# Tables of steps for the engines of a five-stage pipeline, laid out anew

**Profile.** How to read it: one execution, slowest core, us unless ns; L and a number is a source line. 1 busy time by engine, 2 the same in 40 slices (tenths; PEclk the granted TensorE clock), 3 DMA queues, 4 the chain that set the end, 5 groups by cost and what they waited for, 6 DMA issues and landing times. The chain is left out here.

```text
span 1122.5 us, 23331 instructions
## 1 busy us (share of the span) xinstructions
PE 902.4 (80%) x7952; PEld 598.9 (53%) x7952; DVE 797.9 (71%) x2141; ACT 562.0 (50%) x1436; POOL 609.5 (54%) x500
## 2 busy tenths in 40 slices
PE   3678899989899999898899998774529999999400
PEld 1345555655555556565556565543317888888300
DVE  4347788798888888878988887634126777777275
ACT  0234454454463554545545545523218888888235
POOL 0124157476575584565755845634422666666685
PEclk8899999899999999899999998956559999999855
DMA  9961101101101011011011010100011233332185
GB/s 201 173 76 32 36 11 49 47 19 47 40 26 47 17 39 54 12 47 44 21 47 37 26 50 1 64 9 3 9 36 53 87 99 98 103 107 69 42 287 162
DMA packets 48466, 68.20 MB, mean 61 GB/s; under 512 B 6390, under 2 KB 31296, under 8 KB 48288
## 3 DMA queue, kind: packets, MB, share of 16 engines
q1 hardware_dynamic: 31776, 48.40, 17.6%
q0 software_dynamic: 8192, 14.97, 4.1%
q10 hardware_dynamic: 8448, 4.20, 1.2%
HBM read 31.49 MB, written 38.01 MB: 62 GB/s over the span
## 5 line engine op out<-in xcount | busy, mean ns | idle before, releaser
L482 POOL DMA_INDIRECT parts<-tile_out,tile_dest x128 | 137.3, 1073 | 95.6 <-issue 64.7
L1383 POOL DMA_INDIRECT slots_in<-x_rows,slot_scatter x128 | 139.5, 1090 | 50.2 <-issue 50.2
L1334 POOL TENSOR_TENSOR ln_rstd<-ln_var,powers 128x4 f32<-128x4 f32 x48 | 47.7, 1004 | 192.5 <-DVE ln_var L1233 180.8
L1340 POOL TENSOR_TENSOR mixed<-mixed,x_in 128x512 f32<-128x512 f32 x80 | 93.9, 1190 | 67.2 <-DVE mixed L1096 67.0
L436 DVE TENSOR_TENSOR act_low<-act_h,act_high 128x512 fp32r<-128x512 f32 x128 | 85.4, 688 | 54.3 <-ACT act_high L386 54.3
L1136 DVE COPY_PREDICATED att<-mask,wkv_banks 128x512 f32<-128x512 uint32 x112 | 81.0, 723 | 27.8 <-PE wkv_banks L757 27.1
L1334 POOL TENSOR_TENSOR rc<-rc_sq,powers 128x32 f32<-128x32 f32 x16 | 87.3, 5458 | 22.9 <-DVE rc_sq L1190 22.9
L757 PEld LDWEIGHTS wkv_banks<-recep,key 64*64 64x64 f32 x3072 | 56.9, 139 | 71.4 <-issue 69.7
L757 PE MATMUL wkv_banks<-recep,key 64*64 64x64 f32 x3072 | 69.1, 229 | 20.9 <-DVE key L1126 15.5
L386 ACT CAST act_high<-act_h 128x512 fp32r<-128x512 f32 x128 | 76.0, 623 | 0.0
L715 PE MATMUL mix<-lora,lora_bz 128*128 128x512 f32 x128 | 67.1, 628 | 1.2 <-ACT lora L898 1.2
(11 more groups left out here) (270 smaller groups left out, 2562.9 us busy)
## 6 DMA issues: line engine op xcount, KB each, us to landing
slots_in<-empty_slot SPq DMA_DIRECT2D x8, 1040.0 KB, 22.6
tile_in<-slots_in SPq DMA_DIRECT2D x32, 260.0 KB, 2.7
parts<-no_output SPq DMA_DIRECT2D x16, 512.0 KB, 3.6
part_in<-parts SPq DMA_DIRECT2D x16, 512.0 KB, 4.5
expert_par<-experts SPq DMA_DIRECT2D x8, 514.5 KB, 4.4
x_in<-x_t SPq DMA_DIRECT2D x16, 256.0 KB, 2.7
x_res<-x_t SPq DMA_DIRECT2D x16, 256.0 KB, 2.8
out_dram<-y_out ACTq DMA_DIRECT2D x16, 256.0 KB, 2.9
```

The source lines that it names most:

```text
L482: nc.gpsimd.indirect_dma_start(parts, bass.IndirectOffsetOnAxis(ap=tile_dest[:, u, r:r + 1], axis=0), tile_out[:, b, r, :], None, bounds_c ...
L1334: return g.tensor_tensor(out, in_, powers[:, which, 0:n], ALU.pow)
L1340: g.tensor_tensor(mixed[:, f, :], mixed[:, f, :], x_in[:, 1:T + 1], ALU.add).then_inc(sem["mixed_ready"], 1)
L1383: g.indirect_dma_start(slots_in, bass.IndirectOffsetOnAxis(ap=slot_scatter[:, n * SUB + c:n * SUB + c + 1], axis=0), x3_rows[:, n, c, :], ...
```

**Timings so far.**

- median of three runs: 1116.61 us (1114.16 to 1117.16)
- the profiled execution: 1124.32 us, span 1122.5 us
- TensorE matmul busy: 902.4 us (80%)
- VectorE, ScalarE, GpSimd busy: 797.9, 562.0, 609.5 us
- stretch from 0 to 50 us: TensorE 24.23, VectorE 20.80, ScalarE 7.83, GpSimd 5.46 us busy
- stretch from 300 to 450 us: TensorE 141.35, VectorE 127.38, ScalarE 75.16, GpSimd 93.25 us busy; clock 0.97
- stretch from 450 to 600 us: TensorE 137.10, VectorE 126.69, ScalarE 76.44, GpSimd 95.07 us busy; clock 0.97
- one execution in a turn (timeline from 400 us): power 128x32 on GpSimd 5.46 us; VectorE steps with no sum of GpSimd beside them: 128x512 0.69 us, 128x32 0.19 us; the eight matmuls of GRU 6 together 0.96 us
- stretch from 750 to 850 us: TensorE 48.29, VectorE 30.96, ScalarE 28.02, GpSimd 37.68 us busy; clock 0.59

**Task.**

```python
x = L0_attn_x                                   # (16, 512, 128)
x = _layernorm(x + _L0_attn_ref(x, ...))        # RWKV-6: token shift, five low-rank mixes, decayed linear attention
x = _layernorm(x + _L0_ffn_ref(x, ...))         # router with prototypes, 8 experts of 32, top 2
x = _layernorm(x + _L1_attn_ref(x, ...))        # minGRU: gates and a scan over the tokens
x = _layernorm(x + _L1_ffn_ref(x, ...))         # router, 8 experts of 512, top 2, capacity 2048, scatter and gather
...
# RWKV-6, one head:  y = r @ (S + u*kv);  S = exp(-exp(w))*S + kv
# minGRU:            h_t = (1-z_t)*h_{t-1} + z_t*g(t_t)
# router:            rank = cumsum(sel) - sel; keep = rank < cap; buf[e, rank] = token
```

**Change tried.** The five tables of order are laid out anew. On TensorE and VectorE the loop's boundary is moved to another step, with the lags counted from there, and some neighbours change places: on TensorE GRU 4 comes behind MIX 7 and FFN 5 instead of ahead of them, and GRU 6 comes ahead of WKV 10. On GpSimd the sums MIX 4, MIX 5 and MIX 6 stand around FFN 2 and ahead of GRU 5; before, MIX 5 and MIX 6 came behind GRU 5 and FFN 5. The DMA queue of SyncE loads a row's x_in at lag 1, and issues x_res and the clearing steps at lag 3. What the steps do is not changed:

```diff
@@ -578,33 +578,33 @@
         T_SQ, T_VAR, T_ROWS, T_GATED, T_O, T_VAR1, T_X1 = 12, 13, 18, 19, 20, 21, 21
         MIX, WKV, FFN, GRU, PICK = range(5)
         SP_ORDER = (
-            (MIX, 0, 0), (WKV, 7, 1), (MIX, 2, 0),
+            (WKV, 7, 3), (MIX, 0, 1), (MIX, 2, 3),
         )
         PE_ORDER = (
-            (FFN, 9, 4), (MIX, 16, 2), (FFN, 10, 4), (WKV, 1, 2), (WKV, 18, 3), (FFN, 11, 4), (WKV, 2, 2),
-            (WKV, 20, 3), (FFN, 12, 4), (MIX, 2, 1), (FFN, 13, 4), (WKV, 3, 2), (GRU, 0, 4), (WKV, 21, 3),
-            (WKV, 4, 2), (GRU, 1, 4), (MIX, 3, 1), (FFN, 0, 3), (WKV, 5, 2), (MIX, 4, 1), (FFN, 1, 3),
-            (FFN, 3, 3), (WKV, 6, 2), (MIX, 5, 1), (MIX, 6, 1), (GRU, 4, 4), (FFN, 5, 3), (WKV, 7, 2),
-            (MIX, 7, 1), (WKV, 8, 2), (WKV, 9, 2), (MIX, 8, 1), (WKV, 10, 2), (GRU, 6, 4), (MIX, 9, 1),
-            (MIX, 11, 1), (MIX, 13, 1), (WKV, 0, 1), (GRU, 9, 4),
+            (WKV, 20, 2), (FFN, 11, 3), (WKV, 2, 1), (FFN, 12, 3), (MIX, 2, 0), (FFN, 13, 3), (WKV, 3, 1),
+            (MIX, 3, 0), (WKV, 21, 2), (GRU, 0, 3), (WKV, 4, 1), (FFN, 0, 2), (GRU, 1, 3), (WKV, 5, 1),
+            (FFN, 1, 2), (MIX, 4, 0), (MIX, 5, 0), (WKV, 6, 1), (MIX, 6, 0), (FFN, 3, 2), (WKV, 7, 1),
+            (MIX, 7, 0), (FFN, 5, 2), (GRU, 4, 3), (WKV, 8, 1), (WKV, 9, 1), (MIX, 8, 0), (GRU, 6, 3),
+            (WKV, 10, 1), (MIX, 9, 0), (MIX, 11, 0), (MIX, 13, 0), (GRU, 9, 3), (WKV, 0, 0), (FFN, 9, 2),
+            (WKV, 18, 1), (MIX, 16, 0), (FFN, 10, 2), (WKV, 1, 0),
         )
         ACT_ORDER = (
-            (MIX, 14, 2), (FFN, 9, 4), (WKV, 19, 3), (MIX, 16, 2), (FFN, 11, 4), (WKV, 20, 3), (GRU, 0, 4),
-            (MIX, 2, 1), (WKV, 21, 3), (GRU, 1, 4), (FFN, 0, 3), (FFN, 1, 3), (FFN, 4, 3), (WKV, 7, 2),
-            (GRU, 4, 4), (WKV, 8, 2), (FFN, 6, 3), (GRU, 6, 4), (MIX, 8, 1), (WKV, 12, 2), (MIX, 10, 1),
-            (MIX, 12, 1), (MIX, 13, 1), (PICK, 1, 4),
+            (MIX, 12, 1), (MIX, 13, 1), (PICK, 1, 4), (FFN, 9, 3), (WKV, 19, 2), (MIX, 14, 1), (MIX, 16, 1),
+            (WKV, 20, 2), (FFN, 11, 3), (MIX, 2, 0), (WKV, 21, 2), (GRU, 0, 3), (FFN, 0, 2), (GRU, 1, 3),
+            (FFN, 1, 2), (FFN, 4, 2), (WKV, 7, 1), (GRU, 4, 3), (WKV, 8, 1), (FFN, 6, 2), (GRU, 6, 3),
+            (MIX, 8, 0), (WKV, 12, 1), (MIX, 10, 0),
         )
         DVE_ORDER = (
-            (WKV, 2, 2), (FFN, 12, 4), (WKV, 21, 3), (FFN, 13, 4), (WKV, 3, 2), (WKV, 4, 2), (MIX, 3, 1),
-            (GRU, 1, 4), (GRU, 2, 4), (WKV, 5, 2), (FFN, 1, 3), (MIX, 4, 1), (GRU, 3, 4), (FFN, 2, 3),
-            (WKV, 6, 2), (MIX, 5, 1), (WKV, 7, 2), (MIX, 6, 1), (GRU, 5, 4), (MIX, 7, 1), (FFN, 4, 3),
-            (WKV, 9, 2), (FFN, 6, 3), (GRU, 7, 4), (PICK, 0, 4), (WKV, 13, 2), (FFN, 8, 3), (MIX, 0, 0),
-            (WKV, 18, 2), (WKV, 0, 1), (FFN, 10, 3), (FFN, 11, 3), (WKV, 1, 1), (GRU, 11, 4), (GRU, 12, 4),
-            (WKV, 19, 2), (MIX, 1, 0), (MIX, 20, 1),
+            (FFN, 6, 3), (PICK, 0, 4), (WKV, 13, 2), (FFN, 8, 3), (WKV, 18, 2), (GRU, 11, 4), (WKV, 0, 1),
+            (FFN, 10, 3), (WKV, 19, 2), (FFN, 11, 3), (GRU, 12, 4), (MIX, 0, 0), (WKV, 1, 1), (MIX, 1, 0),
+            (WKV, 21, 2), (FFN, 12, 3), (WKV, 2, 1), (MIX, 20, 1), (FFN, 13, 3), (WKV, 3, 1), (MIX, 3, 0),
+            (WKV, 4, 1), (WKV, 5, 1), (FFN, 1, 2), (GRU, 1, 3), (MIX, 4, 0), (FFN, 2, 2), (MIX, 5, 0),
+            (WKV, 6, 1), (GRU, 2, 3), (GRU, 3, 3), (WKV, 7, 1), (MIX, 6, 0), (MIX, 7, 0), (GRU, 5, 3),
+            (FFN, 4, 2), (WKV, 9, 1), (GRU, 7, 3),
         )
         POOL_ORDER = (
-            (GRU, 5, 4), (FFN, 5, 3), (MIX, 5, 1), (GRU, 10, 4), (MIX, 6, 1), (MIX, 7, 1), (MIX, 8, 1),
-            (WKV, 13, 2), (FFN, 12, 3), (WKV, 21, 2), (GRU, 16, 4), (MIX, 4, 0), (FFN, 2, 2),
+            (WKV, 21, 2), (FFN, 12, 3), (GRU, 16, 4), (MIX, 4, 0), (MIX, 5, 0), (FFN, 2, 2), (MIX, 6, 0),
+            (GRU, 5, 3), (FFN, 5, 2), (MIX, 7, 0), (GRU, 10, 3), (WKV, 13, 1), (MIX, 8, 0),
         )
 
         FILL = 5
```

**After the run.** Change in run time: -0.87%.

The kernel took 1106.89 us (median, 1104.66 to 1107.08) against 1116.61 us before, a ratio of 0.9913 (95% interval 0.9893 to 0.9932): 9.7 us or 0.9% faster. The profiled execution of the kernel before took 1124.32 us, 7.7 us over its median, and that of the change 1107.08 us, so the two traces differ by more (17.2 us) than the medians do.

The account below looks back on a forecast made before the run. TensorE was taken to bound the pipelined turn of 43.9 us. Gains of 15 to 20 us over 15 turns plus 7 us at the start, less a few for returning waits, gave about 19 us: 1098 us, range 1076 to 1120.

Parts of the forecast that it names:

- the forecast's sum: Whole kernel: 15 to 20 us over 15 turns plus 7 us at the start, 22 to 27; about 19 us after deductions.
- The term for the gap before WKV 10: TensorE, pipelined turns: GRU 6, about 1 us, moves into the wait for VectorE's state, 1.4 us a turn.
- The term for VectorE's steps beside GpSimd's sums: Pipelined turns: sums move beside PSUM-reading steps; about 2 to 3 us of VectorE's turn back, only what TensorE awaits counts.
- the stalls of 1.2 and 0.8 us that the forecast had read: VectorE beside GpSimd sums: gru_y 1.86 us against some 0.69 alone, a 128x32 addition 0.97 against 0.2.
- The start: VectorE at 30 to 41 us: stands 11.6 us for row 1's x_in; some 7 us should go.
- The clearing: Slot clearing issued two turns later, behind the next rows' loads; a scatter might wait for it, a few us taken off.
- The way to the other side: Pipelined turns: late GRU 4 makes GRU 6 delay WKV 10 over 1 us a turn; about 1128 us; slower chance 0.16.

**Why the prediction was right in its direction and half as large.**

The forecast was 1098 us (1076 to 1120), faster; 1106.89 us was measured. The sign and the range held. The gain was half of what was forecast, and most of it came from turns that the forecast's sum did not contain: that the total stayed in the range is in part luck.

**Where the 9.7 us came from.** The sum put 15 to 20 us into the full turns of the pipelined part, 1.0 to 1.3 us in each. That term failed: by the traces the twelve full turns took 531.2 us before and 529.0 us after, 0.2 us a turn. At the high clock the turn is 0.4 us shorter (43.8 to 43.4 us), and at a lower clock it is mostly longer (43.9 to 44.8 us). The main cause of the measured gain is the way the pipelined part runs out. From the thirteenth of sixteen rows (counted at the start of its gru_y, the GRU's output) to the end of the kernel it took 451.8 us before and 442.9 us after. The three last turns fell from 134.1 to 123.0 us, nearly all of it in the first two of them, and what follows them grew from 317.7 to 319.9 us. This is no accident of one trace: the six kernels with the old tables or with one part of them changed took 450.8 to 456.9 us from there to the end, the five with the new tables or with one part put back or cut 442.8 to 449.4 us. The prediction didn't look at those turns at all. Which reordering shortens them is not shown; that the length of each row's own chain of steps counts once the engines are less full is a reading, not a result.

The loads are a second part, as far as the runs show: with SyncE's table of the change alone the kernel took 5 us less (2 to 8). How much of that is in the whole change stays open. In the five kernels with all the new tables or all but one move of them the first gru_y came at 133.4 to 138.3 us, no earlier than in kernels with the old loads (130.3 to 146.3 us), and the new tables with the old loads were not tried. The parts don't add up to 9.7 us.

**Which moves shorten the last turns is open.** The o product (WKV 20 and 21, the end of a row's attention) stands ahead of the expert sum (FFN 11 and 12) in the new tables. With it put back behind, 4.3 of the 8.9 us were lost and the kernel took 1146.5 us; with that pair turned round in the old tables nothing was won there. Alone in the old tables, GRU 6 ahead of WKV 10 left that stretch at 451.9 us, and GpSimd's table left it at 455.1 us. The other way round, the last turn but one stayed at 39.0 to 40.0 us in the new tables with GpSimd's sums put back, with GRU 6 put back and with the o product put back; it was 44.3 to 45.7 us in all kernels made from the old tables. One wait goes with it: in that turn TensorE waits 2.0 us for VectorE's key scaling before the change, and no such wait is in the trace after it. That the router's power (128x32 on GpSimd) starts ahead of gru_y in the new tables fits too. Neither was tried.

**The term for the gap before WKV 10 (1.4 us a turn, filled by GRU 6): the wait went, the time didn't.** It fell to 0.15 us. But with this swap alone in the kernel before, the kernel took 1116.94 us, a ratio of 0.9994: the matmul of the receptance then waited 1.4 us a turn for GpSimd's sum. In the kernel of the change the swap is a condition and not a gain. With it put back the kernel took 1152.6 us, 45.7 us more: the new VectorE table reads GRU 6's logits early and stands still for 1.9 us when they are late, TensorE had 1.3 us a turn more outside its busy time, and the rest of the longer turn came with a lower clock (0.93).

**The term for VectorE's steps beside GpSimd's sums: 1.8 us a turn came back, of 2 to 3 forecast, and one new stall took its worth.** gru_y and scores, the two steps that had been read as slowed by a sum beside them, lost theirs as forecast. But with two sums now ahead of the router's power, rc_sq, a step of 0.18 us on VectorE in the router's norm, stands 2.04 us beside them, and VectorE's key scaling behind it makes TensorE wait for 2.3 us. With those two sums cut to 8 columns the kernel took 1078.2 us, 28.7 us less. The prediction had counted the stalls that go and had not laid the new GpSimd table beside the new VectorE table to see which step meets the sums next. The same cut in the kernel before changed nothing in all (1.0012), although gru_y fell to 0.68 us there too: turns at a clock of 1.00 took 43.0 instead of 43.8 us, and every second turn ran at 0.93 and took 45.9 us. So the stalls of 1.2 and 0.8 us that the forecast had read were worth at most 0.8 us a turn in the old tables, and the clock took that back.

**The start: 7 us forecast, 5 us measured with the loads alone.** VectorE's stand before the second row's x_in was 4.1 us with the loads alone and 11.6 us in the trace that the forecast was read from, but 5.8 to 9.1 us in four other kernels with the old loads: the one trace that was read stood out. In the kernel of the change VectorE doesn't wait for that load, and waits 7.1 us for TensorE instead. The clearing, now 16.6 us of queue time behind the third row's load, held up nothing that the trace shows.

**The way to the other side didn't come.** It had GRU 4 later and GRU 6 not ready in time. GRU 4 is later, but the small power of its variance starts 0.25 us after ln_var, with no other work of GpSimd in front of it, and GRU 6 runs right behind its neighbour.

**What the sum lacked altogether is the clock.** In one kernel, the kernel before with the two sums cut, turns of the same work took 42.94 us at a granted clock of 1.00 and 45.86 us at 0.93. What a lower clock costs depends on what the turn waits for: in the kernel before, turns at 0.96 took 43.95 us and turns at 1.00 43.78 us, so waits took up most of the loss (TensorE had 2.6 us outside its busy time in the one and 3.9 us in the other); in the kernel after they took 44.8 us at 0.96 against 43.4 us at 0.99. With the rc_sq stall gone the clock stayed at 1.00 and a turn at 41.6 us. But less waiting and a higher clock don't always go together: with the o product put back behind the expert sum, TensorE stood 6.5 us a turn outside its busy time, and nine of twelve turns ran at 1.00. A stall is thus not worth its own length: those of VectorE beside the sums came to nothing in the old tables, and the wait of 1.8 us behind rc_sq cost 2.5 us a turn in the new ones.

**What to carry to other kernels.**

When the steps of several engines are laid out anew, read the worth of each removed stall from who waits behind it and not from its length, compare turns at a like clock, and lay the new orders side by side to see which small step now meets the long one. A part of a new order can be worthless or harmful without the rest: tried alone in the old tables, the loads gave -5 us, GRU 6 ahead of WKV 10 gave 0, the o product ahead of the expert sum +94 and GpSimd's table +96 us. Where a pipeline of sixteen rows fills and drains, look at those turns by themselves; here the last ones carried what the full turns didn't.

**What the runs showed of the hardware.**

In the kernel of the change VectorE stood behind both of two sums that GpSimd ran back to back: rc_sq began 0.17 us after the first sum and ended at 304.33 us, when the second had ended at 304.28 us. A step can thus lose more than one instruction of the other engine. A VectorE step of PSUM and dx (mixed, L1096) took 0.74 us with no sum near it, and two of them took 1.40 us together (from 309.58 us) beside a sum that ran from 309.85 to 310.94 us. The page "SBUF — State Buffer" of the Trainium skill (section "Who interferes with whom") has it that VectorE and GpSimd share a second pair of ports as an exclusive lock, which steps with two SBUF inputs and some copies and scalar steps take; the trace agrees with 2.04 against 0.18 us for a scalar step. The same section says that whoever issues first has the pair for the whole instruction; in a turn of the kernel before gru_y started 0.19 us ahead of the sum by the trace and still took 1.86 instead of 0.69 us, and the measurement decides.

The granted clock fell to its lower level of 1.2 GHz in the midst of a part in which TensorE was busy for over 90% of the time. In the long turn of the kernel before, slices of 4 us, columns as above:

```profile
456.00:460.00 4.00, 2.71 (x24) 1.82 (x23) 3.13 (x12) 2.84 (x8) 3.67 (x4) 1.00 0.00 0
460.00:464.00 4.00, 3.55 (x18) 2.24 (x18) 3.80 (x8) 3.27 (x19) 3.92 (x5) 1.00 0.00 0
464.00:468.00 4.00, 2.79 (x43) 2.01 (x43) 3.53 (x16) 2.72 (x6) 1.13 (x2) 1.00 0.23 66
468.00:472.00 4.00, 4.00 (x18) 2.27 (x18) 2.86 (x10) 0.59 (x1) 1.65 (x1) 0.70 0.00 0
472.00:476.00 4.00, 4.00 (x40) 2.19 (x38) 3.40 (x9) 1.31 (x3) 0.00 (x0) 0.50 0.00 0
476.00:480.00 4.00, 4.00 (x44) 2.17 (x44) 3.18 (x11) 1.66 (x3) 0.00 (x0) 0.95 0.00 0
```

Waits alone don't decide it either, as turns with 6.5 us outside TensorE's busy time ran at a clock of 1.00 (in the kernel of the change with the o product put back behind the expert sum).
